# A fused attention and feed-forward kernel: another prologue (relative bias laid out by transfers, weights rounded by a converting transfer, linear heads on ScalarE, other orders and banks)

**Profile.** How to read it: one execution, slowest core, us unless ns; L and a number is a source line. 1 busy time by engine, 2 the same in 40 slices (tenths; PEclk the granted TensorE clock), 3 DMA queues, 4 the chain that set the end, 5 groups by cost and what they waited for, 6 DMA issues and landing times.

```text
span 301.3 us, 5024 instructions
## 1 busy us (share of the span) xinstructions
PE 287.2 (95%) x1572; PEld 241.6 (80%) x1572; DVE 238.4 (79%) x683; ACT 179.1 (59%) x292; POOL 120.0 (40%) x155
## 2 busy tenths in 40 slices
PE   6989898999999999999999999999999999999990
PEld 4579767889888888889887888889888888777990
DVE  4796978976888698976888698976888678757754
ACT  2569523776455834776455834776455834686980
POOL 2544245134733256134733255134733244113602
PEclk9799999999999999999999999999999999999997
DMA  6900020010200001010200011010200011000011
GB/s 161 382 9 3 0 70 2 1 36 3 70 0 26 9 26 43 0 35 0 70 0 20 15 29 41 0 35 0 70 0 0 0 36 34 0 2 0 3 35 39
DMA packets 14000, 9.83 MB, mean 33 GB/s; under 512 B 898, under 2 KB 13060, under 8 KB 13988
## 3 DMA queue, kind: packets, MB, share of 16 engines
q1 hardware_dynamic: 13600, 9.45, 10.2%
q10 hardware_dynamic: 388, 0.22, 0.3%
HBM read 7.57 MB, written 2.10 MB: 32 GB/s over the span
## 4 chain that ended last, share of the span: by engine, by line
PE 80%; DVE 9%; POOL 2%; issue 2%; ACT 2%; DMA 2%; SPq 1%; DVEq 0%; POOLq 0%; ACTq 0%
PE bank L404 26%; PE bank L405 25%; PE bank L377 8%; PE bank L387 4%; DMA x_in<-in_x 2%; PE bank L360 2%; PE bank L364 2%; PE bank L351 2%; DVE x_hat L758 2%; PE bank L467 1%; PE bank L395 1%; DVE bn_x L747 1%; POOL rstd_x L1066 1%; PE bank L328 1%; PE bank L329 1%
## 5 line engine op out<-in xcount | busy, mean ns | idle before, releaser
L653 ACT ACTIVATE gelu_t<-bank,vec 128x512 f32<-128x512 f32 (+1 forms) x72 | 47.3, 657 | 52.6 <-PE bank L405 52.3
L404 PE MATMUL bank<-h_hi,ffn_hi 128*128 128x512 f32 (+1 forms) x180 | 66.2, 377 | 0.5 <-DVE h_lo L873 0.5
L405 PE MATMUL bank<-h_lo,ffn_hi 128*128 128x512 f32 (+1 forms) x180 | 64.8, 369 | 0.0
L404 PE MATMUL bank<-g_hi,ffn_hi 128*128 128x512 f32 (+1 forms) x144 | 51.9, 370 | 0.0
L405 PE MATMUL bank<-g_lo,ffn_hi 128*128 128x512 f32 (+1 forms) x144 | 51.7, 369 | 0.0
L645 ACT ACTIVATE silu_h<-bank,vec 128x512 f32<-128x512 f32 (+1 forms) x36 | 23.0, 641 | 29.0 <-PE bank L405 28.9
L404 PEld LDWEIGHTS bank<-h_hi,ffn_hi 128*128 128x128 f32 x180 | 33.8, 188 | 7.3 <-issue 1.0
L405 PEld LDWEIGHTS bank<-h_lo,ffn_hi 128*128 128x128 f32 x180 | 33.8, 188 | 5.1
L887 DVE TENSOR_TENSOR h_lo<-gelu_t,h_hi 128x512 fp32r<-128x512 f32 (+1 forms) x36 | 26.7, 760 | 12.7 <-ACT h_hi L655 12.6
L1096 POOL TENSOR_SCALAR h_hi<-silu_h 128x512 fp32r<-128x512 f32 (+1 forms) x36 | 26.1, 725 | 21.9 <-DVE silu_h L867 21.9
L404 PEld LDWEIGHTS bank<-g_hi,ffn_hi 128*128 128x128 f32 x144 | 27.0, 188 | 5.3 <-issue 0.2
(11 more groups left out here) (127 smaller groups left out, 572.2 us busy)
## 6 DMA issues: line engine op xcount, KB each, us to landing
ffn<-in_ffn_w SPq DMA_DIRECT2D x5, 512.0 KB, 8.3
x_res<-in_x SPq DMA_DIRECT2D x8, 256.0 KB, 3.1
x_in<-in_x SPq DMA_DIRECT2D x7, 256.0 KB, 2.8
out_x<-y_out SPq DMA_DIRECT2D x7, 256.0 KB, 2.4
att<-in_att_w SPq DMA_DIRECT2D x1, 320.0 KB, 4.8
ffn<-in_ffn_w SPq DMA_DIRECT2D x1, 256.0 KB, 9.0
out_x<-y_out SPq DMA_DIRECT2D x2, 128.0 KB, 2.6
hot<-in_one_hot ACTq DMA_DIRECT2D x1, 128.0 KB, 3.1
```

The lines of the kernel that those rows point to most:

```text
L404: pe.matmul(ps, ffn_hi[:, w], hi, start=start, stop=False)
L405: return pe.matmul(ps, ffn_hi[:, w], lo, start=False, stop=stop)
L653: act.activation(gelu_t[:, m, s], bank[b0 + m][:, s], ACT.Gelu, scale=col(scale + m))
```

**Timings so far.**

| | before |
|---|---|
| median time | 305.64 us (305.6 to 305.66, 3 runs) |
| profiled execution, its own time | 303.19 us |
| span of its trace | 301.3 us, granted clock 0.988 |
| PE busy | 287.2 us (95%) |
| DVE busy | 238.4 us (79%) |
| ACT busy | 179.1 us (59%) |
| POOL busy | 120.0 us (40%) |
| chain that ended last | PE 80%, DVE 9%, POOL 2%, issue 2%, ACT 2%, DMA 2% |

**Reference program.**

```python
def _L0_attn_ref(x, ...):                     # G = 32, HID = 256, QK = 128
    normed = _layernorm(x, ln_g, ln_b)
    hid = silu(normed @ W_h + b_h)
    v, gate = hid[..., :HID], hid[..., HID:]
    qk = silu(normed @ W_qk + b_qk)
    heads = qk[..., None, :] * os_gamma + os_beta
    quad_q, lin_q, quad_k, lin_k = [heads[..., h, :] for h in range(4)]
    # quadratic part: inside groups of 32 tokens
    sim = einsum('bgid,bgjd->bgij', quad_q, quad_k) / G
    sim = sim + _rel_pos_bias(rel_emb, G, QK ** 0.5)   # one 32 x 32 matrix from 32 buckets
    quad_out = einsum('bgij,bgje->bgie', relu(sim) ** 2, vg)
    # linear part: inside a row of n = 256 tokens
    lin_kv = einsum('bgnd,bgne->bde', lin_k, vg) / n
    lin_out = einsum('bde,bgnd->bgne', lin_kv, lin_q)
    return (gate * (quad_out + lin_out)) @ W_out + b_out + x

def _L0_ffn_ref(x, ...):                      # weights hold -1, 0 and 1, hidden size 512
    h = silu(tlin(x, w1)) * tlin(x, w2)
    h = gelu(tlin(h, h1)); h = gelu(tlin(h, h2))
    return tlin(h, w3)

x = x + _layernorm(_L0_attn_ref(_layernorm(x), ...))
x = x + _layernorm(_L0_ffn_ref(_layernorm(x), ...))
```

**Change tried.** All of it lies ahead of the loop. The 32x32 relative bias is now computed as one row on one partition by a product with one column of stationary data, scaled by ScalarE, and laid out into the four diagonal blocks by four transfers on SyncE's queue, issued after the loads of the weights and of chunk 2; the product with a widened embedding, the mask multiplication on GpSimd and the reduction on VectorE are gone. The rounded feed-forward weights come from DRAM a second time, through six transfers issued by GpSimd that convert fp32 to fp32r, in place of six casts on ScalarE. The linear heads of chunks 0 and 1 are made on ScalarE instead of GpSimd. Chunk 1 has a buffer of its own, so that chunk 2 is loaded without a wait. The first similarities and the `qk` product of chunk 1 use other PSUM banks, the three terms of a `qk` product stand in another order, four of the filling products ahead of the turn of `x1_hat` are left out, and the calls on each engine stand in another order. The steps of the loop are otherwise as before. The host prepares the one-hot table with its two position axes exchanged, and `own_keys` is no longer an input.

```diff
...
 WARM_UP = 9
-WAIT_NORM, WAIT_SPLIT = 7, 5
+WAIT_NORM, WAIT_SPLIT = 3, 5
 MASKED = -1e38
...
         hot = sb("hot", [BUCKETS, GROUP * GROUP])
-        own_key = sb("own_key", [P, GROUP])
         rel = sb("rel", [BUCKETS, 1])
-        rel_wide = sb("rel_wide", [BUCKETS, P])
-        rel_group = sb("rel_group", [P, GROUP])
+        rel_row = sb("rel_row", [1, GROUP * GROUP])
         rel_bias = sb("rel_bias", [P, P])
...
         x_in = sb("x_in", [P, TILES, DIM])
+        x_in1 = sb("x_in1", [P, TILES, DIM])
         x_res = sb("x_res", [P, TILES, DIM])
...
         silu_t, h0 = silu_h0[:, 0:KF, :], silu_h0[:, KF:2 * KF, :]
-        rel_picked = silu_h0[:, 0:2, :].rearrange("p m n -> p (m n)").rearrange(
-            "p (q k) -> p q k", k=GROUP)
-        rel_all = silu_h0[:, 2:4, :].rearrange("p m n -> p (m n)").rearrange(
-            "p (q k) -> p q k", k=GROUP)
         h0_hi = sb("h0_hi", [P, KF, CHUNK], F32R)
...
         vec_in, att_in, x_loaded, res_loaded = sem("vec_in"), sem("att_in"), sem("x_loaded"), sem("res_loaded")
+        x1_loaded = sem("x1_loaded")
         rel_in, ident_in, bout_in, bias_in = sem("rel_in"), sem("ident_in"), sem("bout_in"), sem("bias_in")
...
         lnb_set, bias_ps, bias_added, bias_split = sem("lnb_set"), sem("bias_ps"), sem("bias_added"), sem("bias_split")
-        rel_wide_set, rel_ps, rel_all_set, rel_set, gqk_set = (
-            sem("rel_wide_set"), sem("rel_ps"), sem("rel_all_set"), sem("rel_set"), sem("gqk_set"))
-        ffn_rounded, lo_summed, lo_ps, lo_total_set, exact_flag_set = (
-            sem("ffn_rounded"), sem("lo_summed"), sem("lo_ps"), sem("lo_total_set"), sem("exact_flag_set"))
+        rel_ps, rel_row_set, rel_bias_in, gqk_set = (
+            sem("rel_ps"), sem("rel_row_set"), sem("rel_bias_in"), sem("gqk_set"))
+        ffn_hi_in = [sem(f"ffn_hi_in{p}") for p in range(len(FFN_PIECES))]
+        lo_summed, lo_ps, lo_total_set, exact_flag_set = (
+            sem("lo_summed"), sem("lo_ps"), sem("lo_total_set"), sem("exact_flag_set"))
...
-            return ("x", i - 1, x_in) if follows_another(i) else ("x0", 0, x_res)
+            if not follows_another(i):
+                return "x0", 0, x_res
+            return "x", i - 1, x_in1 if isinstance(i, int) and i == 1 else x_in
+
+        def qk_bank(i):
+            return B_OTHER if isinstance(i, int) and i == 1 else B_TOK
+
+        def sim_bank(i):
+            return (B_TOK, B_SAME0)[i] if isinstance(i, int) and i < 2 else B_SIM
...
-                if follows_another(i) and not (isinstance(i, int) and i == 1):
+                if not isinstance(i, int):
                     sp.wait_ge(x_hat_set, i)
...
             sp.dma_start(ident[:, :], identity).then_inc(ident_in, 16)
-            load_x(1)
+            sp.dma_start(x_in1[:, :, :], x_chunks[1]).then_inc(x1_loaded, 16)
             sp.dma_start(att[:, WOUT:ATT_COLS], att_w[:, WOUT:ATT_COLS]).then_inc(out_w_in, 16)
...
             load_x(2)
+
+            sp.wait_ge(rel_row_set, 1)
+            for g in range(P // GROUP):
+                s = slice(g * GROUP, (g + 1) * GROUP)
+                sp.dma_start(rel_bias[s, s], rel_row[:, :].rearrange("p (k q) -> p k q", q=GROUP)
+                             ).then_inc(rel_bias_in, 16)
             with sp.Fori(1, CHUNKS - 2) as i:
...
                 pe.wait_ge(xt_hi_set, i + 1)
-                pe.wait_ge(xt_lo_set, i + 1)
                 if follows_another(i) and not bank_is_free:
                     pe.wait_ge(y_att_set, i)
-                ps = bank[B_TOK][:, :]
+                ps = bank[qk_bank(i)][:, :]
                 w = slice(WQK, WQK + DIM)
                 pe.matmul(ps, att_hi[:, w], xt_hi[:, :], start=True, stop=False)
-                pe.matmul(ps, att_hi[:, w], xt_lo[:, :], start=False, stop=False)
-                pe.matmul(ps, att_lo[:, w], xt_hi[:, :], start=False, stop=True).then_inc(qk_ps, 1)
+                if not follows_another(i):
+                    pe.wait_ge(att_split, 1)
+                pe.matmul(ps, att_lo[:, w], xt_hi[:, :], start=False, stop=False)
+                pe.wait_ge(xt_lo_set, i + 1)
+                pe.matmul(ps, att_hi[:, w], xt_lo[:, :], start=False, stop=True).then_inc(qk_ps, 1)
...
                 for k in blocks:
-                    if k == KH - 1 and follows_another(i):
+                    if k == KH - 1 and sim_bank(i) == B_GATE[k]:
                         pe.wait_ge(sim_biased, i + 1)
...
                 pe.wait_ge(quad_heads, i + 1)
-                if not follows_another(i):
-                    pe.wait_ge(gate_set, KH)
                 for t in range(TILES):
-                    last = pe.matmul(bank[B_SIM][:, cols(t)], head_t[:, QUAD_K, cols(t)],
+                    last = pe.matmul(bank[sim_bank(i)][:, cols(t)], head_t[:, QUAD_K, cols(t)],
                                      head_t[:, QUAD_Q, cols(t)], start=True, stop=True)
...
-            pe.wait_ge(rel_in, 48)
-            pe.wait_ge(rel_wide_set, 1)
+            pe.wait_ge(rel_in, 32)
             for n in range(2):
-                last = pe.matmul(bank[B_REL[n]][:, :], rel_wide[:, :], hot[:, n * CHUNK:(n + 1) * CHUNK],
+                last = pe.matmul(bank[B_REL[n]][0:1, :], rel[:, :], hot[:, n * CHUNK:(n + 1) * CHUNK],
                                  start=True, stop=True)
...
             keep_busy(KEEP_BUSY)
-            pe.wait_ge(att_split, 1)
             project_qk(0)
             project_gate(0)
+            similarities(0)
+            pe.wait_ge(rel_row_set, 1)
+            linear_scores(0)
             pe.wait_ge(bias_split, 1)
-            pe.wait_ge(gqk_set, 1)
             project_v(0)
-            similarities(0)
+            mix(0)
             turn_x_hat(1)
-            pe.wait_ge(rel_all_set, 1)
-            linear_scores(0)
-            pe.wait_ge(qk_set, 1)
+            pe.wait_ge(out_w_in, 16)
+            project_out(0)
             project_qk(1, bank_is_free=True)
-            mix(0)
-            project_v(1, range(TILES // 2))
-            pe.wait_ge(out_w_in, 16)
-            pe.wait_ge(qk_set, 2)
-            project_out(0)
-            project_v(1, range(TILES // 2, TILES))
+            project_gate(1, [0])
+            project_v(1)
             similarities(1)
             linear_scores(1)
-            project_gate(1)
+            project_gate(1, [1])
             pe.wait_ge(v_set, 3)
...
-            pe.wait_ge(ffn_rounded, len(FFN_PIECES))
+            for p in range(len(FFN_PIECES)):
+                pe.wait_ge(ffn_hi_in[p], 16)
             pe.wait_ge(exact_flag_set, 1)
...
                 act.wait_ge(qk_ps, i + 1)
-                act.activation(qk_t[:, :], bank[B_TOK][:, :], ACT.Silu,
+                act.activation(qk_t[:, :], bank[qk_bank(i)][:, :], ACT.Silu,
                                bias=bias_gqk[:, KH:KH + 1]).then_inc(qk_set, 1)
+
+            def linear_heads(i):
+
+                act.wait_ge(qk_set, i + 1)
+                for h in (LIN_Q, LIN_K):
+                    last = act.activation(head_t[:, h, :], qk_t[:, :], ACT.Identity,
+                                          bias=col(C_BETA + h), scale=col(C_GAMMA + h))
+                last.then_inc(lin_heads, 1)
...
                         1.0 / ROW).then_inc(other_set, 1)
-
-            def round_ffn(p):
-                a, b = FFN_PIECES[p]
-                act.wait_ge(ffn_in[p], 16)
-                act.copy(ffn_hi[:, a:b], ffn[:, a:b]).then_inc(ffn_rounded, 1)
...
             act.dma_start(hot[:, :], one_hot).then_inc(rel_in, 16)
-            act.dma_start(own_key[:, :], own_keys).then_inc(rel_in, 16)
             act.wait_ge(consts_set, 1)
...
             act.copy(att_hi[:, :], att_g).then_inc(att_rounded, 1)
-            round_x_hat(0)
             act.wait_ge(rel_ps, 1)
             for n in range(2):
-                last = act.copy(silu_h0[:, 2 + n, :], bank[B_REL[n]][:, :])
-            last.then_inc(rel_all_set, 1)
-            round_ffn(0)
+                last = act.mul(rel_row[:, n * CHUNK:(n + 1) * CHUNK], bank[B_REL[n]][0:1, :], float(DIM) ** 0.5)
+            last.then_inc(rel_row_set, 1)
+            round_x_hat(0)
             act.wait_ge(gqk_set, 1)
             activations_qk(0)
+            linear_heads(0)
             activations_gate(0)
+            weigh_other_tile(0)
             activations_v(0)
+            sum_ffn_low(0)
+            sum_ffn_low(1)
             round_x_hat(1)
-            weigh_other_tile(0)
-            round_ffn(1)
-            act.wait_ge(lin_heads, 1)
+            sum_ffn_low(2)
             act.wait_ge(quad_heads, 1)
             activations_qk(1)
-            round_ffn(2)
-            for p in range(3, len(FFN_PIECES)):
-                round_ffn(p)
-            sum_ffn_low(0)
-            sum_ffn_low(1)
-            activations_v(1, [0])
-            sum_ffn_low(2)
+            linear_heads(1)
+            activations_gate(1, [0])
             sum_ffn_low(3)
-            activations_v(1, [1])
+            activations_v(1)
```

(66 more changed lines are left out.)

**Estimate beforehand.** TensorE was taken to bound the kernel once the loop runs. First mix 1.7 us later, second mix 2.8 later behind the projection, less 0.9 for fillers, gave +3.6, so 309.2 us, between 304.4 and 312.8.

**Outcome.** The edit cost 2.9% of the run time.

The changed kernel takes 315.66 us (median of 4 runs, 313.07 to 315.95) against 305.62 us for the kernel before in the same comparison: a ratio of 1.0287, with a 95% interval of 1.0218 to 1.0355, so 6.7 to 10.8 us were lost, with 8.8 us as the estimate. The profiled execution took 313.07 us, with a span of 311.3 us instead of 301.3.

A forecast was written before the change was run, and what follows sets the result against it.

The forecast's parts named there:

- the loop is untouched and only the start of the first feed-forward product counts: Whole kernel: TensorE bounds the unchanged loop, so only when the first feed-forward product starts matters, 42.6 us before.
- SyncE's queue would delay the bias: Before the loop: bias transfers stand behind SyncE's loads and chunk 2, arriving near 21.5 to 22 us, not 19.6.
- 4 to 5 of 6.5 us of converting traffic ahead of the bias: Shared DMA engines: rounded weights take 6.5 us at 420 GB/s, of which 4 to 5 pass before the bias.
- Two inputs: DMA before the loop: 2.75 MB more for rounded weights, and SyncE's queue full at about 420 GB/s until some 15.5 us.
- The 1.5 us that I allowed for the bias's own landing: End of SyncE's queue: the bias transfers themselves were given about 1.5 us to land.
- This term: First mix, waiting for the bias: it would start near 24 us, 1.7 us later than before.
- the second mix would come later behind the projection: After the output projection: second mix about 8.8 us behind it instead of 6.0, a loss of 2.8 us.
- four fillers less would save 0.9 us: TensorE before the loop: leaving out four filling products would save some 0.9 us.
- The way to the other side: Before the loop: bias through by 17 us, first mix near 19.6, time 304.8 us; chance of faster 0.2.

**Why the prediction went the right way and far too short.**

The prediction was 309.2 us (304.4 to 312.8), from a ready bias later than before, a later second mix, and fewer fillers. The kernel got slower, as forecast, but by 8.8 to 10.0 us instead of 3.6, above the range.

**The main cause.** The relative bias, four transfers of 4 KB each, was issued last in the queue of SyncE, behind the loads of the weights and of chunk 2, while six converting transfers of GpSimd moved another 2.88 MB through the same engines. It landed at 24.9 us, and VectorE waited 8.8 us for it; the first biased similarities had started at 19.7 before. Two edits of the changed kernel show it from two sides. With the bias transfers alone moved to ScalarE's queue the time was 1.0012 of the kernel before (interval 0.9979 to 1.0046, 304.21 us), instead of 1.0287. With the converting transfers alone held back until the bias had landed it was 1.0052 (1.0004 to 1.0101, 305.3 us), and the bias landed at 18.9 us. The converting transfers put into the kernel before, where no transfer lays out the bias, cost nothing clear of the noise: 1.0012 (0.998 to 1.0044).

The Trainium skill, page "DMA: Bandwidth & Descriptors", section "Queues, rings and completion order", says that each DMA engine takes its queues in turn, a packet at a time, and works through one queue in the order of its ring. The runs agree: under the same load of some 400 GB/s the small transfers needed 6.1 us (median) on ScalarE's queue, which held nothing else by then, and 13.7 us at the end of the full one.

**Step by step.**

- That the loop is untouched and only the start of the first feed-forward product counts: right. It moved from 42.6 to 52.1 us, and what follows took 259.2 instead of 258.7 us.
- That SyncE's queue would delay the bias: right in kind, too small in size, and the first of the two steps that failed. I expected 4 to 5 of 6.5 us of converting traffic ahead of the bias, which gave 21.5 to 22 us. In fact it was all of it: the engines ran at about 400 GB/s until some 22.5 us and were empty at 24.3, and the bias was the last to land, at 24.9. With the converting transfers held back it was 6.0 us earlier. Two inputs were low as well: the six transfers move 2.88 and not 2.75 MB, 7.2 us at 400 GB/s, and in the kernel before the engines ran dry at 16.2 and not 15.5 us. The 1.5 us that I allowed for the bias's own landing came from no row; it landed 0.6 us after the engines had run dry. The first mix started at 27.05 us, 4.8 later than before, and not 1.7. This term alone is short by 3.1 us.
- That the second mix would come later behind the projection, since the qk, gate and value products of chunk 1 no longer stand ahead of it: +2.8 was forecast, +2.64 measured (8.66 us instead of 6.02).
- That four fillers less would save 0.9 us: right, and another 0.5 us was saved behind the second mix. In the kernel before, the transposes had also waited 0.3 us there for `x_hat`.
- Missing from the sum was the clock, the second step that failed, +3.5 us in the trace. TensorE idled 7.8 us ahead of the first mix, the granted clock between 24 and 27 us was 0.50, that is 1.2 of 2.4 GHz, and the mix took 5.48 instead of 3.69 us. The second mix, after gaps of 1.14 and 0.57 us with two short products between them, took 5.38 us, and the granted clock between 43 and 49 us was 0.72. With filling products in these waits both took 3.69 us. The wait for the bias explains the first one only: with the bias transfers on a queue of their own, the profiled execution still had a second mix of 5.38 us, while with the converting transfers held back both took 3.69. What this is worth over many executions was not settled: 312.14 us with the fillers and 313.78 us without, with overlapping intervals.

The Trainium skill, page "TensorE: Matmul & The Clock Gate", part 1, has the same two levels, 1.2 GHz for an idle and 2.4 GHz for a busy engine. The trace of the changed kernel agrees: 0.50 ahead of the slow mix, while no product ran, and 1.00 between 16 and 20 us.

The sum in the trace: +5.26 for the bias, -0.47 between it and the first mix, +1.79 for the first slow mix, +2.64 for the second mix's later start, +1.69 for its slow run, -1.4 behind it, +9.5 us in all.

**The way to the other side** that I had named was a bias that gets through by 17 us, a first mix near 19.6 and a time slightly below that of before (-2.7 for the earlier first mix, +2.8 for the later second, -0.9 for the fillers). Neither edit reached it: the bias landed near 19.6 us with its own queue and at 18.9 us with the converting transfers held back. In the latter trace the first mix started at 21.03, 1.2 us earlier than before, the second came 2.6 us later behind the projection, 1.4 us were saved behind it, and the first feed-forward product started at 42.6 us, as before. So with a bias at 19 us or later the other parts of the change, the removed mask and reduction, the freed ScalarE and the new orders, together give no gain that can be measured (1.0012 and 1.0052). What they would give with an earlier bias was not measured. The casts were tried only together with the converting transfers, without a gain; the orders and banks were not tried alone.

**What to carry to other kernels.**

A small transfer on which a chain waits should not be issued behind bulk loads in the same queue, even if those loads aren't urgent: add up the bytes that all queues move until it can land, at the measured rate, and assume that it lands last. Bytes added elsewhere, here weights that were fetched a second time, cost time here only where an urgent transfer stood at the end of a full queue beside them; ask of each prologue which transfer has a reader waiting, and give it a queue of its own or hold the bulk back. A wait of several us ahead of TensorE can cost more than its own length, because the products behind it then run slower: here 1.8 us more after a wait of 7.8 us and 2.2 us more after one of 11.1. The sum should have a term for it.

**What the runs showed of the hardware.**

- Transfers of 4 KB, each from a row on one partition into a 32x32 block, landed 6.1 us (median) after their issue even on a queue that held nothing else, while the engines ran at about 390 GB/s, and 6.7 us at the end of the queue of the bulk loads with the converting transfers held back.
- TensorE fell to half the clock after short gaps too: of 1.14 and 0.57 us ahead of the second mix, where 16 products then took 5.38 instead of 3.69 us, in four traces. The same order of products with the same gaps kept the full clock in the trace with the converting transfers held back, so that the gaps alone do not decide it.
- The changed kernel's own executions lie apart by up to 3.7 us on one chip (311.38 to 315.1), with mean granted clocks of 0.979 and 0.968. The bias landed at 24.9 us in one of its traces and at 26.9 in another, on runs of two comparisons, and the slow first mix took 5.48 and 5.93 us; differences of this kind are of that size, but which of them made it was not shown.
- The load of chunk 1 (256 KB, issued at 2.8 us in every trace) landed 5.2 to 8.2 us after its issue, whether the converting transfers ran beside it or not.
